# Moving two one-plus steps from GpSimd to VectorE, and a layer norm's intermediates from SBUF to PSUM

## The diff under test

The one-plus of each gate is a step of VectorE's list and no longer of GpSimd's: for group 0 between `shift1(1)` and `mixes(1, 0)`, for group 1 between `scan(1, 1)` and `outer(1, 2)`. The order is otherwise as it was. `u` and `ug` are written in place in the bank that held the projection; the SBUF area loses their two parts, and its other parts move up.

```diff
-                        [("u", CM), ("ug", CM), ("xh1", CM), ("sx1", CM),
+                        [("xh1", CM), ("sx1", CM),
...
             def residual0(i, m):
-                v.tensor_tensor(tile(T[i]["u"], m), T[i]["bank"][3 - m][:, 0:E], tile(T[i]["xb"][:, :], m), ALU.add)\
+                v.tensor_tensor(of_bank(T[i], 3, m), of_bank(T[i], 3, m), tile(T[i]["xb"][:, :], m), ALU.add)\
...
             def spread0(i, m):
-                spread(i, m, 0, "u", T[i]["u"], "st0", "mv0")
+                spread(i, m, 0, "u", of_bank(T[i], 3, m), "st0", "mv0")
...
             def ugf(i, m):
-                v.scalar_tensor_tensor(tile(T[i]["ug"], m), tile(T[i]["u"], m), moments(T[i], 0)[:, 2 * m:2 * m + 1],
+                v.scalar_tensor_tensor(of_bank(T[i], 3, m), of_bank(T[i], 3, m), moments(T[i], 0)[:, 2 * m:2 * m + 1],
                                        gamma_row, ALU.subtract, ALU.mult).then_inc(S["ug"], 1)
...
             def x0f(i, m):
-                v.scalar_tensor_tensor(tile(T[i]["x0"][:, :], m), tile(T[i]["ug"], m), rstds(T[i], 0)[:, m:m + 1],
+                v.scalar_tensor_tensor(tile(T[i]["x0"][:, :], m), of_bank(T[i], 3, m), rstds(T[i], 0)[:, m:m + 1],
...
+            def gatep(i):
+                one_plus(i, "ge", T[i]["gg"], "ge1")
...
 VectorE's list
             normal1(1, 0); normal1(1, 1); outer(0, 0); scan(0, 0); xxgp(1); xxxp(1); outer(0, 1); shift1(1)
-            mixes(1, 0); mixes(1, 1); mixes(1, 2); outer(0, 2); ggate(0); scan(0, 1); outer(0, 3); decp(1)
-            scan(0, 2); scan(0, 3); outer(1, 0); bonusf(0); scan(1, 0); outer(1, 1); scan(1, 1); outer(1, 2)
-            ggate(1); scan(1, 2); outer(1, 3); xhgf(0, 0); scan(1, 3); gate(0, 0); bonusf(1); receive(1, 3)
+            gatep(0); mixes(1, 0); mixes(1, 1); mixes(1, 2); outer(0, 2); ggate(0); scan(0, 1); outer(0, 3)
+            decp(1); scan(0, 2); scan(0, 3); outer(1, 0); bonusf(0); scan(1, 0); outer(1, 1); scan(1, 1)
+            gatep(1); outer(1, 2); ggate(1); scan(1, 2); outer(1, 3); xhgf(0, 0); scan(1, 3); gate(0, 0)
...
 GpSimd's list
-            def gatep(i):
-                pool.wait_ge(S["ge"], i + 1)
-                g.tensor_scalar(T[i]["gg"], T[i]["gg"], 1.0, LN_MAX, ALU.add, ALU.min).then_inc(S["ge1"], 1)
...
-            gatep(0); add_x1(1); add_x(1, 1); add_x(1, 2); add_x(1, 3); add_x(1, 4); receivep(0, 1)
-            receivep(0, 2); receivep(0, 3); gatep(1); rk1f(1); receivep(1, 0); receivep(1, 1); receivep(1, 2)
-            outp(0, 0); outp(0, 1); outp(1, 0)
+            add_x1(1); add_x(1, 1); add_x(1, 2); add_x(1, 3); add_x(1, 4); receivep(0, 1); receivep(0, 2)
+            receivep(0, 3); rk1f(1); receivep(1, 0); receivep(1, 1); receivep(1, 2); outp(0, 0); outp(0, 1)
+            outp(1, 0)
```

More of the change, by code:

```diff
@@ L653, in spread @@
                 dve.wait_ge(S[after], 2 * i + m + 1)
-                v.bn_stats(stats(T[i], k, m), tile(src, m)).then_inc(S[done], 1)
+                v.bn_stats(stats(T[i], k, m), src).then_inc(S[done], 1)
                 dve.wait_ge(S[done], 2 * i + m + 1)
@@ L658, in spread0 @@
             def spread0(i, m):
-                spread(i, m, 0, "u", T[i]["u"], "st0", "mv0")
+                spread(i, m, 0, "u", of_bank(T[i], 3, m), "st0", "mv0")
             def spread1(i, m):
-                spread(i, m, 1, "x0", T[i]["x0"][:, :], "st1", "mv1")
+                spread(i, m, 1, "x0", tile(T[i]["x0"][:, :], m), "st1", "mv1")
             def spread2(i, m):
-                spread(i, m, 2, "x2", T[i]["x2"], "st2", "mv2")
+                spread(i, m, 2, "x2", tile(T[i]["x2"], m), "st2", "mv2")
             def ugf(i, m):
@@ L827, in _ @@
             normal1(1, 0); normal1(1, 1); outer(0, 0); scan(0, 0); xxgp(1); xxxp(1); outer(0, 1); shift1(1)
-            mixes(1, 0); mixes(1, 1); mixes(1, 2); outer(0, 2); ggate(0); scan(0, 1); outer(0, 3); decp(1)
-            scan(0, 2); scan(0, 3); outer(1, 0); bonusf(0); scan(1, 0); outer(1, 1); scan(1, 1); outer(1, 2)
-            ggate(1); scan(1, 2); outer(1, 3); xhgf(0, 0); scan(1, 3); gate(0, 0); bonusf(1); receive(1, 3)
[L831 to L836, removed]
+            gatep(0); mixes(1, 0); mixes(1, 1); mixes(1, 2); outer(0, 2); ggate(0); scan(0, 1); outer(0, 3)
+            decp(1); scan(0, 2); scan(0, 3); outer(1, 0); bonusf(0); scan(1, 0); outer(1, 1); scan(1, 1)
+            gatep(1); outer(1, 2); ggate(1); scan(1, 2); outer(1, 3); xhgf(0, 0); scan(1, 3); gate(0, 0)
+            bonusf(1); receive(1, 3); res2(0, 0); spread2(0, 0); xhgf(0, 1); normal2(0, 0); gate(0, 1)
+            xhgf(1, 0); xhgf(1, 1); shift2(0, 0); mixk(0, 0); res2(0, 1); gate(1, 0); spread2(0, 1); gate(1, 1)
+            mixr(0, 0); normal2(0, 1); res2(1, 0); spread2(1, 0); res2(1, 1); spread2(1, 1); shift2(0, 1)
+            normal2(1, 0); mixr(0, 1); mixk(0, 1); rgatep(0, 0); normal2(1, 1); shift2(1, 0); mixk(1, 0)
+            mixr(1, 0); shift2(1, 1); rgatep(0, 1); mixr(1, 1); mixk(1, 1); rgatep(1, 0); rgatep(1, 1)
+            rkf(0, 0); rkf(0, 1); rkf(1, 0); rkf(1, 1); outf(1, 1)
         @block.scalar
```

## What the kernel has to compute

```python
# layer 0: 32 query heads, 8 key/value heads, head size 8
attn = softmax(q k^T / sqrt(8) + mask)
x = attn v @ Wo + bo + x
x = (x - mean(x)) * rsqrt(var(x) + 1e-6) * gamma + beta
# layer 1
xn = ln(x); sx = token_shift(xn)
x5 = xn + sx * (maa_stack + tanh((xn + sx * maa_x) @ w1) @ w2)     # five mixes
w = exp(-exp(time_decay + tanh(x5[1] @ dw1) @ dw2))
r, k, v = x5[3] @ Wr.T, x5[0] @ Wk.T, x5[2] @ Wv.T
g = silu(x5[4] @ Wg.T)                                             # the gate
for t in range(64):                                                # per head, 8 x 8 state
    a = outer(k_t, v_t); out_t = r_t @ (u * a + s); s = a + w_t * s
x = x + groupnorm(out) * g @ Wo.T
x = x + sigmoid(xr @ Wr2.T) * (square(relu(xk @ Wk2.T)) @ Wv2.T)   # xk, xr from ln(x)
```

## The kernel as it stood

| what | value |
|---|---|
| time, median of 3 | 125.48 us (125.45 to 126.84) |
| the profiled execution: time, span | 126.58 us, 124.8 us |
| spans of the cores | 122.9 to 124.8 us |
| busy, TensorE | 113.8 us (91%) |
| busy, VectorE | 94.8 us (76%) |
| busy, ScalarE | 78.2 us (63%) |
| busy, GpSimd | 58.9 us (47%) |
| VectorE, second pair of scans of group 1 | 91.03 to 93.37 us |
| ScalarE, inverse of group 1's gate | 92.74 to 94.03 us |
| GpSimd, last three products with r | 93.92 to 100.92 us |

### One profiled run, no edit

The page is one execution under the profiler, slowest core; times in us unless marked ns, Lnnn a source line. Parts: engine busy times, 40 slices in busy tenths (PEclk is TensorE's granted clock), DMA queues, the critical chain, the costliest instruction groups (busy, mean ns, idle before and its releaser), DMA issues.

```text
span 124.8 us, 2427 instructions; the slowest of 8 cores (122.9 to 124.8 us)
## 1 busy us (share of the span) xinstructions
PE 113.8 (91%) x874; PEld 76.5 (61%) x874; DVE 94.8 (76%) x188; ACT 78.2 (63%) x198; POOL 58.9 (47%) x66
## 2 busy tenths in 40 slices
PE   6998999999999899799999959898888987999990
PEld 5673766554676587578765636584424843776970
DVE  0023878999889892589839999697999998899642
ACT  0408399658867896976892970464139904778970
POOL 8007195890000000089187999299999930000051
PEclk9999999999999999999999995999999999999999
DMA  4889998000000000000000000000000000000013
GB/s 95 227 249 318 392 308 319 37 0 5 0 3 3 5 0 5 0 0 0 0 8 0 0 0 0 0 0 0 0 5 3 0 3 0 0 0 5 0 42 126
DMA packets 3484, 6.73 MB, mean 54 GB/s; under 512 B 1040, under 2 KB 1936, under 8 KB 3216
## 3 DMA queue, kind: packets, MB, share of 16 engines
q1 hardware_dynamic: 2880, 6.17, 15.3%
q10 hardware_dynamic: 592, 0.41, 1.2%
HBM read 6.05 MB, written 0.52 MB: 53 GB/s over the span
## 4 chain that ended last, share of the span: by engine, by line
PE 37%; DVE 29%; POOL 9%; ACT 9%; DMA 6%; issue 6%; ACTq 1%; DVEq 0%; POOLq 0%
PE bank L283 33%; DMA cst<-consts 6%; POOL wide L1163 6%; DVE wide L752 4%; DVE mx L631 4%; DVE wide L635 3%; DVE wide L743 3%; DVE stat L654 3%; PE bank L346 2%; POOL small L1151 2%; DVE mid L694 1%; DVE mid L682 1%; DVE mid L788 1%; DVE mid L774 1%; POOL mid L1179 1%
## 5 line engine op out<-in xcount | busy, mean ns | idle before, releaser
L283 PE MATMUL bank<-mid,w_sb 128*128 128x256 f32 (+3 forms) x160 | 28.7, 370 | 2.7 <-issue 0.8
L283 PEld LDWEIGHTS bank<-mid,w_sb 128*128 128x128 f32 (+2 forms) x160 | 21.8, 190 | 10.3 <-issue 4.7
L1181 POOL TENSOR_TENSOR mid<-mid,xn 128x512 f32<-128x512 f32 x8 | 9.8, 1235 | 26.0 <-DVE mid L720 25.7
L752 DVE TENSOR_TENSOR_SCAN wide<-bank,wide 128x512 f32<-128x512 f32 x16 | 18.5, 1205 | 0.3
L1163 POOL TENSOR_TENSOR wide<-small,wide 128x1024 f32<-128x1024 f32 x7 | 16.3, 2360 | 0.7 <-DVE wide L752 0.7
L283 PE MATMUL bank<-wide 128*128 128x512 f32 x32 | 16.0, 608 | 0.6 <-ACT wide L860 0.5
L283 PE MATMUL bank<-w_sb,mid 128*128 128x256 f32 x64 | 15.6, 384 | 0.4 <-DVE mid L770 0.3
L283 PEld LDWEIGHTS bank<-w_sb,mid 128*128 128x128 f32 x64 | 11.6, 190 | 3.1 <-ACT mid L961 0.8
L631 DVE TENSOR_REDUCE mx<-bank 128x8 f32<-128x512 f32 x16 | 10.9, 684 | 3.2 <-PE bank L283 3.1
L743 DVE TENSOR_TENSOR wide<-small,bank 128x1008 f32<-128x1008 f32 x8 | 9.5, 1190 | 4.4 <-PE bank L283 4.4
L635 DVE TENSOR_TENSOR wide<-bank,mx 128x512 f32<-128x512 f32 x16 | 11.1, 691 | 1.1
(11 more groups left out here) (110 smaller groups left out, 199.4 us busy)
## 6 DMA issues: line engine op xcount, KB each, us to landing
w_sb<-w SPq DMA_DIRECT2D x1, 1536.0 KB, 14.2
w_sb<-w SPq DMA_DIRECT2D x1, 1120.0 KB, 10.9
small<-cT SPq DMA_DIRECT2D x2, 256.0 KB, 5.1
small<-xT SPq DMA_DIRECT2D x2, 256.0 KB, 6.6
w_sb<-w SPq DMA_DIRECT2D x2, 256.0 KB, 7.3
xb<-xtok SPq DMA_DIRECT2D x2, 256.0 KB, 9.8
out<-mid SPq DMA_DIRECT2D x4, 128.0 KB, 1.7
rowv_sb<-rowv SPq DMA_DIRECT2D x1, 384.0 KB, 8.8
```

Source lines behind the costliest of these rows:

```text
L283: return nc.tensor.matmul(out, lhsT, rhs, start=start, stop=stop, skip_group_check=True)
L752: v.tensor_tensor_scan(column(T[i]["a"], j), T[i]["bank"][0][:, :], column(T[i]["a"], j), 0.0, ALU.mult, ALU.add).then_inc(S["s"], 1)
L1181: g.tensor_tensor(seqs(T[i]["mix"][n]), seqs(T[i]["mix"][n]), now(T[i]["xn1"][:, :]), ALU.add)\
```

## Expected

VectorE was taken as the bound from 85.75 us to the end of the recurrence, leading the tail. Terms -0.35 + 0.4 + 0.1 came near +0.15 us; with half a chance of a partial wait, 125.8 us was forecast, between 124.7 and 126.9.

## On the chip

New time over old: 1.0063, so slower.

The changed kernel took 126.86 us in the median of 15 runs, the kernel before 125.83 us in the median of 15 runs beside it. The ratio, over the fast runs alone, is 1.0063, with a 95% interval of 1.0037 to 1.0089: slower by 0.6%, about 0.8 us. The medians differ by 1.03 us. All eight cores are longer, with spans of 124.2 to 125.1 us against 122.9 to 124.8 us.

A forecast was written before the change was run, and what follows sets the result against it.

The forecast's parts named there:

- No change beyond 2%, a little slower: Whole kernel: 125.8 us forecast; within 2% given 0.92, faster by over 2% 0.03, slower by over 2% 0.05.
- the sum without a hold: Whole kernel: -0.35 us from the first one-plus, +0.4 from the second, +0.1 of waiting; near +0.15 us.
- half a chance of 1 us on top: Second one-plus beside GpSimd's 2.33 us products: half a chance of a partial wait; 1 us gives about 126.7 us.
- The first move frees TensorE by 0.35 us: Around 70 us: mixes end 0.4 us later, but GpSimd's sum starts near 72.6, not 72.98; TensorE about 0.35 us earlier.
- VectorE waits for TensorE before the last outer product of group 0 and before the first of group 1: At these two outer products VectorE waits for TensorE, so they follow TensorE's gain of about 0.35 us.
- The second one-plus adds 0.4 us and 0.1 us of waiting behind it, and may wait for GpSimd: After 85.75 us, VectorE being the bound: 0.4 us of work, about 0.1 of waiting, possibly a GpSimd product's wait, 2.3 at most.
- two signs of it: VectorE operations stretched before the change, reading SBUF alone: a 1.74 us shift, and one of group 1, 1.50 against 0.48 us.
- The wait behind it: Behind the second one-plus: gate's inverse takes 1.3 us on ScalarE, next outer product only 1.2; about 0.1 us of waiting.
- The layer norm in PSUM gains nothing at the end: Group 1's norm: may spare 1.0 us of stretching, but TensorE's projections end after the normalised tiles are ready; no gain.

## Afterwards

### Why the prediction was right in its direction and low in its size

**The main cause.** The kernel is slower by 0.6% because the second gate's one-plus, moved to VectorE, is held 0.80 us by a GpSimd product in flight, at a point where VectorE sets the time. It took 1.21 us there, against 0.40 us with GpSimd idle beside it. With that product made to wait for the one-plus, and nothing else changed, the ratio to before fell from 1.0063 (1.0037 to 1.0089) to 0.9985 (0.9953 to 1.0017). With the second one-plus back on GpSimd it fell to 0.9933 (0.9903 to 0.9963).

**The account.** On an undisturbed core the recurrence, from VectorE's first outer product to its product with r, took 35.63 us before and 36.56 us after. It became 0.93 us longer: -0.55 us from the first move, +0.33 us for the second one-plus itself, +0.80 us for its wait, and +0.35 us behind it. The last is what remains when GpSimd is kept idle (35.76 us) over the kernel with the one-plus on GpSimd (35.09), less the 0.33. The layer norm gave back 0.09 us. That makes 0.84 us; the measured ratio stands for 0.8 us, and the medians differ by 1.03. Not in this sum is a fall of TensorE's clock, told in the last section, which cost its core another 0.34 us in about half of all cores' executions after the change.

**No change beyond 2%, a little slower: right.** The forecast was 125.8 us from 125.48, that is +0.3 us; measured was +0.6%, and the 126.86 us lie just under the upper end of the range, 126.9. The forecast doesn't follow from its own terms: the sum without a hold was +0.15 us, and half a chance of 1 us on top makes about 126.1 us. The direction, too, hangs on the hold: without it, at 0.9985 of before, the kernel was not measurably slower. The recurrence was 0.13 us longer then, near the sum's +0.15, but that is luck: the gain of the first move had been put 0.20 us too small and the wait behind the second 0.25 us too small, and the two errors cancel.

**The first move frees TensorE by 0.35 us: right in mechanism, and too small.** The gain was 0.55 us. The term that was mis-sized is the one-plus itself. I charged its full 0.4 us to the mixes behind it, but they start only 0.16 us later. Before the change VectorE stood 0.10 us between the shift and the mixes, and the one-plus ran in that time; it also overlapped the step on either side by 0.08 us.

**VectorE waits for TensorE before the last outer product of group 0 and before the first of group 1: half right.** The first of these waits, 1.35 us, was in the trace of only the slowest core, whose TensorE ran at 0.54 of its clock in that stretch. On the others there was none. The second was on all cores, 0.58 us (0.85 on the slowest), and it is gone.

**The second one-plus adds 0.4 us and 0.1 us of waiting behind it, and may wait for GpSimd: here the sum failed.** Without the hold the sum stood at +0.15 us, and the hold was given half a chance, with 1 us as its price. The price was near; the chance was the mistake. The hold was on all eight cores of the changed kernel's trace, 0.80 us long. The timeline before had two signs of it: a shift between SBUF tiles took 1.74 us and ended 0.55 us behind a GpSimd operation, and the layer norm step that took 1.50 us ended 0.27 us behind another. I took that for even odds. The hold could have been sized from the timeline before: GpSimd would start its product an estimated 1.4 us ahead of the one-plus and take 2.36 us over it, which leaves about 0.9.

The Trainium skill, in "SBUF — State Buffer", section "Who interferes with whom", says that VectorE's second pair of SBUF ports is GpSimd's only one, that whoever issues first holds it for the whole instruction, and that a `tensor_scalar` can need both pairs. The traces agree: 1.21 us behind the product, 0.40 us without it. The Trainium skill, in "VectorE: DVE Perf Modes", section "Why PSUM operands drop a tier", says that an operand in PSUM keeps a float32 operation to one element per cycle. That too agrees: with the exp in PSUM the one-plus took 0.67 us and not 0.41, and it wasn't held.

**The wait behind it: too small.** I put 0.1 us where 0.35 us was lost. VectorE stood 0.24 us for ScalarE's inverse, and the rest is start-up of the step that has to wait. Moving the multiplication behind the scans took only 0.12 us back, as it had covered the scan's wait for its own outer product.

**The layer norm in PSUM gains nothing at the end: right within 0.1 us.** The stretched operation went from 1.50 to 0.49 us. The reason given, that an operation takes the same time with and without a PSUM operand, held for the norm's steps (0.49 against 0.48 us) and not for the one-plus, which took 0.67 us from PSUM and 0.41 from SBUF. With the intermediates back in SBUF the kernel stood at 1.0079 (1.0048 to 1.0110) of before, the recurrence was as long as with them in PSUM, and the part ahead of it 0.07 us longer.

**What stays open.** That the shared thing is a port is the Trainium skill's word. The runs show that a GpSimd product between SBUF tiles holds a VectorE operation with its source and result in SBUF, and not one that reads PSUM. The form with scalar operands from SBUF took the same 1.21 us. The layer norm step agrees: beside a GpSimd operation of 1.27 us it took 1.50 us from SBUF to SBUF, and 0.49 us from PSUM to PSUM. Which other VectorE forms are free of the hold was not tried.

### What to carry to other kernels

Before a step moves from GpSimd to VectorE, look up what GpSimd is doing at the instant where it will run: an SBUF-to-SBUF operation can be held to the end of a GpSimd operation in flight, so its price is that rest plus its own length. If it must run there, let it read PSUM, or let the GpSimd operation wait for it; here these gave back 0.53 and 0.80 us. Judge each half of a change alone: one move was worth -0.54 us and the other +1.47 us, and only together did they look like a small loss. Take rows from a core at full clock.

### What the runs showed of the hardware that I had not expected

**An idle TensorE, then half the clock.** In the changed kernel TensorE stands 1.72 us before an outer product's operands, since VectorE comes late with the one before it; this is from the PE timeline of core 0:

```profile
93.48 1.13 PE L283 MATMUL bank<-small,cst 32*128 32x512 f32 x4 [1.72 <-DVE wide L746]
```

On three cores of the trace the clock fell soon behind it. In 60 of 112 cores' executions the mean clock over the span was down to 0.986, as on those three; for executions without a trace only this mean is on record, and not where the fall was. These are the stretches of the kernel after, core 2 and then core 0 (columns as above; 0.50 is 1.2 of 2.4 GHz):

```profile
94.00:96.00 2.00, 2.00 (x9) 1.27 (x6) 2.00 (x3) 1.97 (x6) 0.44 (x1) 0.71 0.01 4
96.00:98.00 2.00, 2.00 (x6) 1.65 (x5) 2.00 (x4) 1.52 (x4) 1.41 (x1) 0.50 0.00 0
98.00:100.00 2.00, 2.00 (x10) 1.71 (x10) 2.00 (x2) 1.34 (x4) 0.94 (x1) 0.94 0.00 0
```

```profile
94.00:96.00 2.00, 2.00 (x11) 1.31 (x8) 2.00 (x3) 1.97 (x7) 0.53 (x1) 1.00 0.01 4
96.00:98.00 2.00, 2.00 (x11) 1.77 (x10) 2.00 (x4) 1.97 (x5) 1.31 (x1) 1.00 0.00 0
98.00:100.00 2.00, 1.98 (x10) 1.40 (x8) 2.00 (x3) 1.21 (x4) 1.05 (x1) 1.00 0.01 4
```

A core with the fall needs 21.11 to 21.13 us from the product with r to its end, one without it 20.77 to 20.78. The three runs that kept the 1.21 us one-plus had the fall in 107 of 240 cores' executions. The three that shortened the idle time, to 0.58, 1.18 and 0.92 us, had it in 0 of 232. The kernel before had a fall in 12 of 400, near 75 us in its profiled execution, behind two short waits of TensorE; there it cost its core 1.69 us. So a late VectorE step can cost a second time through TensorE's clock, by 0.34 us here. No run tells why one core falls and its neighbour doesn't.

**A step between a result and its reader costs less than its length.** A scan starts 0.12 to 0.14 us after the end of the outer product that it needs, and the mixes 0.10 us after that of the shift. A step that doesn't need the one just ahead mostly starts 0.08 to 0.09 us before its end. A 0.41 us one-plus put into such a place delayed what followed by 0.16 us.
